# A mamba stage: the gate moved behind the third scan of the next step, and the residual added by TensorE and copied back by ScalarE

### Which function is being tuned?

```python
def mamba_block(x, ip_w, cw, cb, xp_w, dtp_w, dtp_b, A_log, Dp, op_w):
    xz = jnp.einsum('bsd,ed->bse', x, ip_w)
    xi, z = jnp.split(xz, 2, axis=-1)
    ...                                        # conv over 4 taps
    xi = jax.nn.silu(conv.transpose(0, 2, 1))
    xdbl = jnp.einsum('bse,fe->bsf', xi, xp_w)
    dt, Bm, Cm = jnp.split(xdbl, [DR_, DR_ + DS_], axis=-1)
    dt = jax.nn.softplus(jnp.einsum('bsr,er->bse', dt, dtp_w) + dtp_b)
    A = -jnp.exp(A_log)
    dA = jnp.exp(dt[..., None] * A)
    dBu = dt[..., None] * Bm[:, :, None, :] * xi[..., None]
    def step(h, t):
        da, dbu, c = t
        h = da * h + dbu
        return (h, jnp.einsum('bes,bs->be', h, c))
    ...
    y = ys.transpose(1, 0, 2) + xi * Dp
    y = y * jax.nn.silu(z)                     # the gate
    return jnp.einsum('bse,de->bsd', y, op_w)  # added to x: the residual
# x + mamba_block(rmsnorm(x, norm_w), ...)
```

### What does the change do?

The gate of step n-1 moves in VectorE's order from state 0 to state 2; it stands between the scan and the product of that state. The residual leaves VectorE: TensorE starts the output product's sum with identity times hT, and ScalarE copies the sum from PSUM back into hT (`keep`), at state 5, behind the decay of state 6. TensorE's order is otherwise as it was, and so is GpSimd's.

```diff
@@ TensorE, out_mm
+                pe.matmul(F[1][:, used(n):TOK], ident[:], hT[:, n % NB, used(n):], start=True, stop=False)
                 for i in range(HALF):
                     mm = pe.matmul(F[1][:, used(n):TOK], wo[layer(n) % 2][:, i, :], yz[:, i, used(n):],
-                                   start=(i == 0), stop=(i == HALF - 1))
+                                   start=False, stop=(i == HALF - 1))
                 mm.then_inc(s["out_mm"], 1)
@@ ScalarE
+            def keep(n):
+                act.wait_ge(s["out_mm"], n + 1)
+                t = used(n)
+                a(hT[:, n % NB, t:], F[1][:, t:TOK], ACT.Copy).then_inc(s["res"], 1)
+
@@ ScalarE, beside
                     3: lambda: norm(n + 2) if far else None,
+                    5: lambda: keep(n - 1) if n else None,
@@ ScalarE, behind the last step
+            keep(STEPS - 1)
@@ VectorE
-            def residual(n):
-                dve.wait_ge(s["out_mm"], n + 1)
-                t = used(n)
-                h = hT[:, n % NB, t:]
-                v.tensor_tensor(h, h, F[1][:, t:TOK], ALU.add).then_inc(s["res"], 1)
-
@@ VectorE, amid
-                    0: lambda: gate(n - 1) if n else None,
+                    2: lambda: gate(n - 1) if n else None,
                     6: lambda: normed(n + 2) if far else None,
-                    7: lambda: residual(n - 1) if n else None,
@@ VectorE, behind the last step
             gate(STEPS - 1)
-            residual(STEPS - 1)
```

### What does the profiler show before the change?

One profiled execution on the slowest core, in us unless ns is written; L12 is line 12 of the kernel. 1 busy time (PEld: TensorE's weight loads), 2 busy tenths in 40 slices (PEclk: granted clock), 3 DMA queues, 4 the chain that ended last, 5 costly groups with the idle time before them and its releaser, 6 DMA issues. The chain is left out here.

```text
span 5027.6 us, 63957 instructions
## 1 busy us (share of the span) xinstructions
PE 4313.5 (86%) x18792; PEld 2713.6 (54%) x18792; DVE 3628.7 (72%) x4593; ACT 3092.6 (62%) x7020; POOL 2979.4 (59%) x2190
## 2 busy tenths in 40 slices
PE   6777777877777777777776999999999899999998
PEld 3444444444444444455553666666666366666663
DVE  4988888888888988888886655555556355555563
ACT  5666666666666666666665556666655366666553
POOL 4888888888888888888885333444433034444330
PEclk7999999999999999999997999999999999999999
DMA  4333333333333333333331000000000000000000
GB/s 141 129 125 127 127 127 135 123 126 127 127 134 121 127 125 125 129 134 131 137 136 59 17 15 1 1 1 0 1 7 2 30 1 0 0 0 0 7 0 17
DMA packets 88463, 360.93 MB, mean 72 GB/s; under 512 B 11424, under 2 KB 18496, under 8 KB 88224
## 3 DMA queue, kind: packets, MB, share of 16 engines
q1 hardware_dynamic: 88224, 358.23, 20.0%
HBM read 353.47 MB, written 4.72 MB: 71 GB/s over the span
## 5 line engine op out<-in xcount | busy, mean ns | idle before, releaser
L242 PE MATMUL banks<-st,ident 128*128 128x320 f32 (+1 forms) x4096 | 1381.6, 473 | 526.3 <-POOL st L556 373.4
L548 POOL TENSOR_TENSOR dbu<-dtx,Bb 128x640 f32<-128x640 f32 x1024 | 1552.3, 1545 | 0.1
L242 PEld LDWEIGHTS banks<-st,ident 128*128 128x128 f32 x4096 | 818.8, 210 | 1037.9 <-POOL st L556 491.4
L384 ACT ACTIVATE banks<-dt,aneg 128x320 f32<-128x320 f32 x2048 | 990.9, 521 | 474.9 <-DVE st L472 445.7
L464 DVE TENSOR_TENSOR_SCAN banks<-banks,dbu 128x641 f32<-128x641 f32 x768 | 1145.1, 1491 | 135.5 <-ACT banks L384 122.3
L1252 POOL TENSOR_TENSOR pb_s<-pb_s,rc_s 128x512 f32<-128x512 f32 x512 | 521.4, 1039 | 793.1 <-DVE rc_s L1209 793.1
L1203 DVE TENSOR_REDUCE nmx_s<-banks 128x2 f32<-128x512 f32 x512 | 329.7, 686 | 536.6 <-PE banks L1031 536.6
L472 DVE TENSOR_TENSOR st<-banks,Cb 128x640 f32<-128x640 f32 (+1 forms) x768 | 606.8, 790 | 66.2 <-PE banks L242 0.5
L1146 ACT ACTIVATE pb_s<-banks,nmx_s 128x256 f32<-128x256 f32 x1024 | 470.9, 472 | 250.8 <-DVE nmx_s L1203 250.8
L556 POOL TENSOR_TENSOR st<-st,Cb 128x640 f32<-128x640 f32 (+1 forms) x256 | 403.2, 1575 | 338.3 <-DVE st L464 338.3
L936 POOL TENSOR_TENSOR pb_x<-pb_x,rc_x 128x1024 f32<-128x1024 f32 x96 | 182.5, 1901 | 373.6 <-DVE rc_x L883 373.6
(11 more groups left out here) (146 smaller groups left out, 6301.5 us busy)
## 6 DMA issues: line engine op xcount, KB each, us to landing
Bb<-scratch SPq DMA_DIRECT2D x256, 640.0 KB, 3.8
Cb<-scratch SPq DMA_DIRECT2D x256, 640.0 KB, 3.8
scratch<-bcf SPq DMA_DIRECT2D x64, 40.0 KB, 3.4
hT<-in_xT SPq DMA_DIRECT2D x1, 2048.0 KB, 9.0
cwb<-in_cw SPq DMA_DIRECT2D x8, 256.0 KB
out_xT<-hT SPq DMA_DIRECT2D x8, 256.0 KB, 2.1
wi<-in_wi SPq DMA_DIRECT2D x4, 256.0 KB
weights<-in_L_qT SPq DMA_DIRECT2D x1, 512.0 KB, 4.1
```

The costliest lines, as they stand in the source:

```text
L242: mm = pe.matmul(PY[:, h, used(n):TOK], ident[:], STH[i % RING][:, h, used(n):TOK], start=False, stop=(i == NS - 1))
L384: e = a(DAH[i % 2][:, h, :TOK], dt[n % 2][:, h, :], ACT.Exp, scale=aneg[layer(n) % 2][:, h, i:i + 1])
L548: gp.tensor_tensor(DBUH[i % RING][:, :, :TOK], dtx[n % 2][:], bcast(Bb[i // CHUNK][:, i % CHUNK, :], 1, HALF), ALU.mult).then_inc(s["dbu"], 1)
```

### How fast was the old version?

| what | value |
|---|---|
| median of three runs | 5026.52 us (5025.15 to 5029.66) |
| time of the profiled execution, its span | 5029.44 us, 5027.6 us |
| busy in the stretch 100 to 2830 us (the mamba stage and what follows it): VectorE | 2395.41 of 2730 us |
| TensorE, ScalarE, GpSimd in the same stretch | 2126.30, 1797.52, 2219.74 us |
| one scan (L464), one product by VectorE (L472), mean | 1.491 us, 0.790 us |
| VectorE scans waiting for ScalarE's decay in that stretch | 103.0 us |

### What happened to the run time?

The kernel now needs 4.2% more time.

The changed kernel takes 5237.23 us (5229.42 to 5246.06) against 5027.05 us before: 210 us more, a ratio of 1.0418 with an interval of 1.0400 to 1.0436. The profiled executions have spans of 5244.3 and 5027.6 us.

A forecast was written before the change was run, and what follows sets the result against it. VectorE was taken to pace a mamba step, in lockstep at its start with a chain through three engines. 5026.5 + 135 (gate's move) - 10 (residual) + 20 (lower clock) gave about 5170 us, range 5090 to 5280.

The forecast's parts named there:

- the main mechanism: Start of a mamba step: the gate's chain starts behind scan 2 with only product 2 to hide it; +135 us.
- scan 3 waits about 3.6 us: VectorE behind the late gate: 4.43 us chain, 0.83 us of product 2 hiding it; 227 us lost over 63 steps.
- some of the chain may run at the lower clock: +20 us: TensorE, idle between state 15's sum and the late gate, may run some of the chain at a lower clock; +20 us.
- I credit 10 of the residual's 29.1 us: The residual's 29.1 us leave VectorE, but scan 10 already waits 0.56 us for its decay; 10 us gained.
- The strongest way to the other side: Decay of state 3 ready regardless of the gate: wait and residual simply go, about 4910 us; faster given 0.09.

### Why the time rose, and where the prediction held

The prediction was 5170 us, range 5090 to 5280; 5237 us were measured. The direction and the main mechanism held; the term for the lower clock was far too small, by 105 us. That the total lies only 67 us off is in part luck, as the rest of the sum was about 39 us too high.

**The main cause.** The gate releases a chain through two more engines: TensorE's D product, state 0's sum and z, then ScalarE's copy of z, then the decay of state 3. Before the change VectorE worked through product 0, scans 1 and 2 and product 2 while that chain ran, and in the step starting at 1000 us both ended within 0.03 us of each other. The change put all but product 2 ahead of the gate. Scan 3 then waited for the decay in 62 of 63 steps, 346.7 us in all, where the gate's old wait for TensorE had been 92.4 us. With the gate's move alone the kernel took 5241 us, the whole loss. Of the 210 us lost, 125 came from the lower clock under the chain, as the run with TensorE kept busy until the gate shows (5112 us); the other 85 are the chain at full clock, less what the change saved. Two observations tie the wait to the copy of z: with the copies moved behind the decays of states 4 and 5 in ScalarE's order (and the norm and the residual's copy one or two places later), and the gate left at state 2, scan 3 didn't wait and the time was 5088 us; and in the last step, which copies no z, scan 3 followed at once.

**The step "scan 3 waits about 3.6 us" (227 us lost against 92 won)** was right for a TensorE at full clock. With TensorE kept busy until the gate by products that nothing uses, the wait was 3.72 us in a full step, 223.7 us in all, and the time 5112 us. The sum around it was too high all the same: without its term for the clock it gives 5151 us, 39 us more than this run took. VectorE's waits for decays rose by 203 us and not by 227, mainly because the 19 us that scans 3 and 4 had waited in all before the change are no longer there beside the new wait; and the residual was credited with 10 us, where its 30 us on VectorE went and 8 us came back as waits ahead of the products.

**The step "some of the chain may run at the lower clock: +20 us"** is the one that failed: it was worth 125 us (5237 us against 5112 us). The prediction saw that TensorE would be idle ahead of the late gate, but took the lower clock for an exception. TensorE had finished state 15's sum and stood idle for 3.39 us ahead of the D product in the step around 1036 us, and for 178.7 us ahead of all D products, where it had been idle for 0.92 us in a step and 61.3 us in all; and in all full steps some or all of the chain ran at half clock. The granted clock was 0.50 or 0.51 between gate and scan 3 in every third step or more, and 0.64 to 0.67 on average over that stretch in the others; at 0.50 the D product took 2.50 in place of 1.34 us, and scan 3 waited 5.2 to 6.5 us in the full steps. The prediction should have priced the chain twice, once at each level (3.05 us from the D product's start to the copy of z at 1.00, 5.80 us at 0.50: up to 2.75 us a step), and asked how likely each is for an engine that has just been idle.

**The step "I credit 10 of the residual's 29.1 us"** held for the residual by itself: with its move alone the kernel took 5014 us, 13 us less than before. Beside the late gate it showed as 4 us only (5241 against 5237 us), within the spread of the runs. About half of VectorE's saving went into longer waits (10 us for decays, 6 us ahead of the products); whether ScalarE's new copy and TensorE's identity product fell wholly into slack, or made part of these waits, was not separated.

**The strongest way to the other side** (about 4910 us if the decay of state 3 were ready regardless of the gate) did not come about, because ScalarE takes its instructions in order. The Trainium skill, page "TensorE: Matmul & The Clock Gate", section "Architectural detail: the array is 16× 32×32, not 1× 128×128", says that ScalarE and VectorE are strict first-in, first-out queues. The trace agrees: ScalarE stood for 8.34 us at the copy of z with a decay behind it that needed only scan 1, whose end lay 8 us back when that decay began. When this was mended in ScalarE's order and TensorE was kept busy as well, the kernel took 4942 us, 85 us less than before; a wait of 1.94 us at scan 10 remained (94.6 us over all steps, 43.0 before). In the trace that scan's decay stands behind ScalarE's silu, and the silu waited 2.62 us for a convolution product that TensorE, busy without a gap since the D product, finished late. What TensorE's filling alone would give the kernel before is not known.

### What carries over to other kernels?

A wait that is seen at an instruction may be the cheap end of a chain: before moving that instruction later, follow what it releases, engine by engine in each queue's order, and count what work stays beside the chain. Here the wait at the gate (1.4 us on average, 92.4 us over 64 gates) was cheaper than the wait of 3.7 us that its chain leaves at full clock; with the instructions that wait for the chain's results moved later as well (the copies of z) the kernel still took 5088 us, and only with TensorE kept busy ahead of the gate too did it fall below the kernel before (4942 against 5027 us). And when a move leaves TensorE idle ahead of a chain of matmuls on the critical path, price that chain at half clock as well.

### What did the runs show of the hardware that was not expected?

The lower clock was regular, not rare. In the changed kernel the full steps took turns: scan 3 waited 6.46, 5.4 and 5.3 us, with mean granted clocks of 0.50, 0.65 and 0.66 between gate and scan 3, again and again through the first three layers. Stretches that read between the two levels are mixtures: around 1085 us, where TensorE had been idle for 2.14 us ahead of the D product, half-microsecond slices read 1.00 up to 1083.0 us, 0.50 from 1083.5 to 1086.5 us and 1.00 again from 1087.0 us. The Trainium skill, page "TensorE: Matmul & The Clock Gate", section "What's actually happening", lists two states of the array's clock, 1.2 and 2.4 GHz. The trace agrees: the D product took 1.34 us where the stretch read 1.00 and 2.50 us where it read 0.50.

A mean granted clock said little about the stretch that mattered. With eight unused products ahead of state 13's sum and eight behind state 15's, the mean granted clock of the execution rose from 0.921 to 0.959, yet TensorE was idle for 3.30 us ahead of the gate, the chain ran at 0.50 in the step around 1030 us, and the time fell by only 14 us. With twelve more in each step, the last eight of them held back until scan 1 had ended, the clock between gate and scan 3 was 1.00 in every step, and the time fell by 125 us.
